# Which PSUM banks the self and cross scores of one item take in its first twenty steps

## The edit

A table worked out while the program is built gives each self and each cross exponential its bank, and the exponential that must be done before the bank is written again. In the steps of a stretch before step 20 in which there is an item s-2, all score tiles, self and cross in the order in which they are issued, take turns in banks 0, 6 and 1. In all other steps the self scores keep banks 0 and 1 by turns. In the last two stretches only cross scores are there, and they take turns in all three banks. The waits of PE on earlier exponentials follow from the same table: in the rotation each tile waits for the tile three before it.

```diff
--- before.py
+++ after.py
@@ -320,6 +320,20 @@
         def bank_a(n, a):
 
             return (BANK_B if n == 0 and a < POINTS - A_FROM else BANK_A)[a % 2]
+
+        EXP_BANK, EXP_FREED, held_b = {}, {}, {}
+        for s in range(N + 2):
+            turn = 0
+            for p in range(POINTS):
+                units = [("b_exp", 64 * s + p)] if item(s)[0] else []
+                cross = item(s - 2)[0] and p < 20
+                if cross and p % 5 < 4:
+                    units.append(("xb_exp", 16 * (s - 2) + p // 5 * 4 + p % 5))
+                for kind, u in units:
+                    bank = (BANK_B[0], BANK_2[0], BANK_B[1])[turn % 3] if cross else BANK_B[p % 2]
+                    turn += 1
+                    EXP_BANK[kind, u], EXP_FREED[kind, u] = bank, held_b.get(bank)
+                    held_b[bank] = (kind, u + 1)
 
         def front_banks(n):
 
@@ -786,14 +800,14 @@
                 act.wait_ge(S["b_ready"], u + 1)
                 if p % 4 == 0 and grp >= 2:
                     act.wait_ge(S["b_pv"], grp - 1)
-                a_.activation(GP[:, 4 * (grp % 2) + p % 4, :], PS[:, BANK_B[p % 2], :], ACT.Exp).then_inc(
+                a_.activation(GP[:, 4 * (grp % 2) + p % 4, :], PS[:, EXP_BANK["b_exp", u], :], ACT.Exp).then_inc(
                     S["b_exp"], 1)
 
             def cross_exp(n, h):
                 act.wait_ge(S["xb_ready"], 16 * n + h + 1)
                 if h % 4 == 0 and 4 * n + h // 4 >= 1:
                     act.wait_ge(S["xb_pv"], 4 * n + h // 4)
-                a_.activation(PX[0:NC, h % 4, :], PS[0:NC, BANK_2[0], :], ACT.Exp).then_inc(S["xb_exp"], 1)
+                a_.activation(PX[0:NC, h % 4, :], PS[0:NC, EXP_BANK["xb_exp", 16 * n + h], :], ACT.Exp).then_inc(S["xb_exp"], 1)
 
             def gelu(l, n, m):
                 act.wait_ge(S["ff_ps"], 4 * n + m + 1)
@@ -1079,6 +1093,12 @@
                     ins = t_.transpose(PS[:, dst, P * t:P * t + P], src_of(t), ident[:, :])
                 ins.then_inc(done, 1)
 
+            def bank_freed(before):
+
+                if before:
+                    used, count = before
+                    pe.wait_ge(S[used], count)
+
             def scores_of(n, p):
 
                 l, q, kt, g = 1 + n // B, QUADS[p // 16], p // 4 % 4, p % 4
@@ -1086,16 +1106,15 @@
                 i, j = hd % 2, PAIR[hd // 2]
                 if p % 32 == 0:
                     pe.wait_ge(half_rows(p // 32), 32 * (n + 1))
-                if u >= 2:
-                    pe.wait_ge(S["b_exp"], u - 1)
+                bank_freed(EXP_FREED["b_exp", u])
                 if u < 2:
                     pe.wait_ge(S["a_used"], POINTS - A_FROM)
                 if p in (BURST, BURST + 1) and n >= 2:
                     pe.wait_ge(S["ff_hid"], 4 * (n - 2) + 3 + p - BURST)
-                ins = mm(PS[:, BANK_B[p % 2], :], KSs[n % 2][:, j, P * kt:P * kt + P], QZs[n % 2][i][:, j, :],
+                ins = mm(PS[:, EXP_BANK["b_exp", u], :], KSs[n % 2][:, j, P * kt:P * kt + P], QZs[n % 2][i][:, j, :],
                          stop=l != 1)
                 if l == 1:
-                    ins = mm(PS[:, BANK_B[p % 2], :], identb[:, :], MBT[:, kt, :], start=False)
+                    ins = mm(PS[:, EXP_BANK["b_exp", u], :], identb[:, :], MBT[:, kt, :], start=False)
                 ins.then_inc(S["b_ready"], 1)
 
             def maxima_of(n, a):
@@ -1143,9 +1162,8 @@
                     pe.wait_ge(S["xa_rows"], 32 * (n + 1))
                     pe.wait_ge(S["f_q"], min(n + 4, N))
                     pe.wait_ge(S["f_k"], min(n + 4, N))
-                if u:
-                    pe.wait_ge(S["xb_exp"], u)
-                mm(PS[0:NC, BANK_2[0], :], KCZ[:, j, i, :], QX[:, j, :]).then_inc(S["xb_ready"], 1)
+                bank_freed(EXP_FREED["xb_exp", u])
+                mm(PS[0:NC, EXP_BANK["xb_exp", u], :], KCZ[:, j, i, :], QX[:, j, :]).then_inc(S["xb_ready"], 1)
 
             def cross_values(n, quad):
                 q = QUADS[quad]
```

## The computation

```python
self_out = _attn(q, k, v, attn_mask[None, None]).reshape(b, s, d) @ attn_out_W   # 512 queries x 512 keys
x = x + g_msa * self_out
xc = _ln(x, normc_w) * (1 + sc_x) + sh_x
qc = (xc @ cq_W).reshape(b, s, H, HD)
kc = (cond_tokens @ ck_W).reshape(b, LC, H, HD)                                  # LC = 77
vc = (cond_tokens @ cv_W).reshape(b, LC, H, HD)
cross = _attn(qc, kc, vc, cond_kv_mask[:, None, None, :]).reshape(b, s, d) @ co_W
x = x + g_x * cross
...
h = jax.nn.gelu(xm @ mlp_W1 + mlp_b1, approximate=True)
return x + g_mlp * (h @ mlp_W2 + mlp_b2)
```

## Where the time went without the edit

| | |
|---|---|
| median of three runs | 1772.38 us |
| profiled execution, its own time | 1770.63 us |
| its span | 1768.8 us |
| PE busy | 1393.7 us (79%) |
| DVE busy | 1127.2 us (64%) |
| ACT busy | 927.0 us (52%) |
| share of PE in the chain that ended last | 43% |
| self exponentials (ACT L789) | 768, mean 595 ns, 450.1 us |
| cross exponentials (ACT L796) | 192, mean 593 ns, 113.9 us |

### Profiler output for the unedited kernel

How to read it: one execution, slowest core, us unless ns; L and a number is a source line. 1 busy time by engine, 2 the same in 40 slices (tenths; PEclk the granted TensorE clock), 3 DMA queues, 4 the chain that set the end, 5 groups by cost and what they waited for, 6 DMA issues and landing times.

```text
span 1768.8 us, 29392 instructions
## 1 busy us (share of the span) xinstructions
PE 1393.7 (79%) x10426; PEld 622.4 (35%) x10550; DVE 1127.2 (64%) x4007; ACT 927.0 (52%) x1711; POOL 532.9 (30%) x678
## 2 busy tenths in 40 slices
PE   3456666757657899999999898989898989888655
PEld 3344444533323333333333333333333333333212
DVE  1468686865758677767676767676767676752221
ACT  0114454535521455566657666767576767676322
POOL 3153333341382432423214141414142424101200
PEclk9565656568757899999999999999999999999766
DMA  6241213010020202111202121211121212101100
GB/s 213 37 76 33 39 16 42 3 19 7 1 49 1 46 27 35 39 24 21 42 3 48 14 47 16 45 18 44 19 44 19 44 19 43 25 7 25 22 9 6
DMA packets 62194, 56.90 MB, mean 32 GB/s; under 512 B 26099, under 2 KB 56947, under 8 KB 61576
## 3 DMA queue, kind: packets, MB, share of 16 engines
q1 hardware_dynamic: 46544, 35.10, 11.2%
q0 software_dynamic: 14400, 15.66, 4.9%
q10 hardware_dynamic: 1104, 4.26, 0.7%
HBM read 9.06 MB, written 1.05 MB: 6 GB/s over the span
## 4 chain that ended last, share of the span: by engine, by line
PE 43%; DVE 12%; issue 8%; ACT 7%; POOL 5%; DMA 3%; another core or an unknown queue 2%; POOLq 0%; SPq 0%; DVEq 0%; ACTq 0%
PE PS L1019 39%; PE PS L1079 3%; DMA room<-room 3%; DVE minus_max L1719 3%; ACT hidden L796 2%; POOL room L741 2%; ACT probs L789 2%; DVE cross_minus_max L1894 1%; DVE ctx_keys_stacked L1716 1%; DVE out_normed L1699 1%; DVE stats L1687 1%; ACT x_normed L777 1%; POOL x_normed L585 1%; POOL room L589 1%
## 5 line engine op out<-in xcount | busy, mean ns | idle before, releaser
L789 ACT ACTIVATE probs<-PS 128x512 f32<-128x512 f32 x768 | 450.1, 595 | 332.6 <-PE PS L1019 268.4
L1719 DVE TENSOR_REDUCE minus_max<-PS 128x1 f32<-128x512 f32 x512 | 347.3, 687 | 201.4 <-PE PS L1019 198.9
L1019 PE MATMUL PS<-probs,values 128*32 128x256 f32 (+1 forms) x4096 | 277.7, 370 | 2.8 <-ACT probs L853 1.2
L557 POOL TENSOR_TENSOR rstd<-ve,minus_half 128x4 f32<-128x4 f32 x48 | 49.3, 1026 | 760.2 <-DVE ve L1694 759.8
L1716 DVE CUSTOM_DVE_ANT_0 ctx_keys_stacked<-PS,self_bias 128x512 bf16<-128x512 f32 x256 | 172.2, 688 | 99.0 <-PE PS L1019 77.9
L796 ACT ACTIVATE hidden<-PS 77x512 f32<-77x512 f32 x192 | 113.9, 593 | 78.2 <-PE PS L1019 77.7
L1019 PE MATMUL PS<-room 128*128 128x512 bf16 (+1 forms) x385 | 142.7, 384 | 7.1 <-DVE minus_max L1719 4.0
L1019 PEld LDWEIGHTS PS<-probs,values 128*32 128x32 f32 (+1 forms) x4096 | 88.0, 122 | 150.2 <-issue 95.8
L1019 PE MATMUL PS<-ctx_keys_stacked,room 128*128 128x154 bf16 (+1 forms) x640 | 74.0, 239 | 63.7 <-DVE cross_minus_max L1894 31.6
L1894 DVE TENSOR_REDUCE cross_minus_max<-PS 128x4 f32<-128x308 f32 x192 | 90.9, 473 | 44.9 <-PE PS L1019 41.7
L1019 PE MATMUL PS<-k_stacked,q_stacked 48*64 48x64 bf16 (+1 forms) x700 | 87.0, 278 | 38.1 <-issue 11.5
(11 more groups left out here) (220 smaller groups left out, 2469.8 us busy)
## 6 DMA issues: line engine op xcount, KB each, us to landing
room<-qk_parts SPq DMA_DIRECT2D x144, 32.0 KB
k_stacked<-qk_parts POOLq DMA_DIRECT2D x144, 32.0 KB, 3.3
room<-qk_parts POOLq DMA_DIRECT2D x144, 32.0 KB, 3.4
room<-room SPq DMA_DIRECT2D x72, 64.0 KB
room<-room POOLq DMA_DIRECT2D x72, 64.0 KB, 4.7
weights<-in_wpack ACTq DMA_DIRECT2D x1, 3200.0 KB
q_stacked<-qk_parts SPq DMA_DIRECT2D x48, 64.0 KB
k_stacked<-qk_parts SPq DMA_DIRECT2D x48, 64.0 KB
```

The costliest lines, as they stand in the source:

```text
L557: g.tensor_tensor(rstd_[:, :], ve_[:, :], mhalf[:, :], ALU.pow).then_inc(done, 1)
L789: a_.activation(GP[:, 4 * (grp % 2) + p % 4, :], PS[:, BANK_B[p % 2], :], ACT.Exp).then_inc(S["b_exp"], 1)
L1019: return t_.matmul(o, a, m, start=start, stop=stop, **kw)
L1719: v.tensor_reduce(mneg[:, t, 2 * j + i:2 * j + i + 1], PS[:, bank_a(n, a), :], AX.X, ALU.max, negate=True).then_inc(S["a_used"], 1)
```

## A guess before measuring

The prediction took the last stretch as bound by a serial score-exponential loop and the mixed stretches as loading both PE and ACT. Savings of 9 + 5 + 7 = 21 us gave 1751 us, range 1739 to 1762 us.

## On the chip

The kernel now needs 1.6% less time.

The kernel after takes 1741.12 us, the median of four runs (1738.6 to 1744.59), beside 1771.08 us for four runs of the kernel before. The ratio is 0.9841, with a 95% interval from 0.9813 to 0.9868: by the ratio 28 us faster, between 23 and 33. The profiled execution took 1738.6 us, its span is 1736.8 us, 32.0 us shorter than that of before.

What follows compares the result with a forecast made beforehand.

Steps and rivals of the forecast that it cites:

- the term for stretch 12: Stretch 12, same four groups with projections between: part of PE's 7.8 us idle in 26 us goes, taken as 5 us.
- The last stretch, 9 us: Last stretch, serial loop of score and exponential: three ACT idles of 0.73 us go per group, 2.2 us, four groups.
- The mixed stretches, 0.7 us each, 7 us: Ten mixed stretches, both engines loaded: 1 to 1.5 us each can go, some returns as waits; 0.7 us each kept.
- The floor of 1.1 us for two exponentials: Mixed stretches: two exponentials need at least about 1.1 us, so only about 0.1 us a step can go.
- The way to slower: Self scores in ten stretches: ACT's PSUM copies stall PE 0.6 us at four places, 24 us, ending at 1782; slower 0.04.

## Looking back

### Why the forecast of 1751 us held its range, and which terms missed

The program runs through 14 stretches. In stretches 2 to 11, the mixed ones, the first twenty steps write self scores and cross scores; in stretches 12 and 13 they write cross scores alone, four groups of four, with a cross value product behind each group. The forecast was 21 us less than before, from three terms: 9 us in the last stretch, 5 us in the stretch before it, 7 us in the ten mixed stretches. Measured were 28 us (23 to 33), a time of 1741.1 us, near the low end of the range of 1739 to 1762. The side and the mechanism of the last two stretches were right; the term for stretch 12 was mis-sized (5 us, measured 9.1), because a step was left out: nothing in the sum spoke of TensorE's granted clock.

**The main cause** is the loop of one PSUM bank in the last two stretches. Before, each cross score waited for the exponential of the one before it, so that a score, its exponential of 0.59 us and the handovers ran in series. Spread over three banks, in those two stretches alone, the kernel took 1752.6 us in place of 1771.4, which is 18.8 of the 28 us. At one and the same half clock the sixteen scores of the last stretch with their value products took 19.1 us in place of 28.8, so this part needs no change of clock.

The Trainium skill, in PSUM — Partial Sum Buffer, "PSUM bank collisions raise a hardware error", says that a TensorE write and a ScalarE read of the same partitions of one bank at the same time raise an error. By that rule the wait itself can't be left out; what other banks do is to let it be for an older tile. The trace agrees as far as it goes: with one bank PE's next score stands 0.68 us idle until the exponential ends; a collision was not tried.

**The last stretch, 9 us.** The forecast took three idles of 0.73 us on ACT out of each group of four. At the same clock the measured gain is 9.65 us, so this step was right. A group gained 2.53 us and not 2.2, as four exponentials without idles also overlap a little (2.04 us for four of 0.59), and the third group gave 0.48 us back to a PSUM copy that ACT does between its exponentials. In the profiled execution 2.2 us more came from the clock, which rose in the middle of the stretch. With three banks in the last two stretches alone it did not rise there, so this part varies from one execution to another or from one kernel to another; which, the runs don't tell.

**Stretch 12, 5 us.** The forecast took this from PE's 7.8 us of idle time in 26 us. Measured 9.1 us. This is the term that failed. With one bank as before, but two matmuls that nobody reads behind each cross score, which kept TensorE's clock at full, the stretch took 23.6 us in place of 27.9; with three banks, also at full clock, 18.8 us. So about 4.8 us are the loop, close to the forecast, and 4.35 us are the clock, which fell to half before and didn't after. The added matmuls may have cost some of it themselves, so 4.8 may be a little high: with three banks, one of them behind each score made this stretch 0.8 us longer. The row was there to be read: the window of 1640 to 1666 us had a PEclk of 0.67. I read the idle PE beside it and not the clock. The Trainium skill, in TensorE: Matmul & The Clock Gate, "Part 1: The HAM clock gate", says that the slow clock is the default and that activity of the array releases it. By that rule, breaking the loop packs PE and should give back clock as well; the trace of stretch 12 agrees, 0.69 before and 1.00 after. The last stretch does not: with three banks in the last two stretches alone PE was busy 15.43 of 19.14 us there, by the profile, and the clock stayed at 0.50.

**The mixed stretches, 0.7 us each, 7 us.** With three banks in the mixed stretches alone the kernel took 9.2 us less (6.2 to 12.2). By the traces 6.9 us of this are in the twenty steps, in the whole change too. The rests of the stretches, behind the twenty steps, give 2.6 us in the whole change and 3.1 us with the mixed stretches alone. Of the 2.6 us 1.4 are in stretch 7, whose rest had a granted clock of 0.97 before and 1.00 after. The forecast had nothing for these, and why the clock dips there stays open.

For the twenty steps the size was right, by luck, as its reason was not. I expected 1 to 1.5 us a stretch, of which some would return as a wait on VectorE or a DMA later. None did: where the clock was the same, the rest of a stretch took the same (59.9 us before and after in stretch 8). The floor of 1.1 us for two exponentials was too high too: four ready ones took 2.04 us, so one starts about 0.49 us after the other. The gain of the twenty steps is found in the five steps of a stretch in which two cross scores have no value product of self attention between them. There the cross score comes 0.41 us sooner (0.68 us behind the one before, not 1.09), and the self score behind it waits 0.2 us of its own, so that 0.24 us a step are kept, 1.2 us in five. The cross value products then give back 0.5 us of it, since they wait for exponentials that stand in line behind ACT's other work: in stretch 4 for 0.95 us in the first group, where it was 0.71, and for 0.26 us in the last, where it was none. That leaves 0.7 us.

**The way to slower**, 24 us of new stalls, was that a self score, which now waits for the tile three before it and not four, would stall PE at each of ACT's copies. It is there, but small and elsewhere: 0.2 us at five self scores a stretch, about 1 us a stretch and not 2.4, and the cross score ahead of each had gained more. At ACT's copies the self scores do not wait.

### What to carry to other kernels

Where one engine writes a PSUM bank that another reads, count the tiles in flight: with one bank the two engines take turns, and a second bank takes most of that away (8.2 of 9.65 us here), the third the rest. The gain is largest in the phases in which nothing else fills the gaps, at the end of a pipeline, and small in those where both engines are loaded already (0.7 us in 29), though ten of these made a third of the whole here. And when a change closes gaps on TensorE, read the granted clock of the stretch. Where it stands at half, the gaps' own time need not be the whole price, as in stretch 12; nor need closing them bring the clock back, as in the last stretch with three banks in the last two alone.

### What the runs showed of the hardware

The loop of the last stretch, with one bank, kept TensorE busy, by the profile, for 17.87 of 28.79 us, with no idle over 0.7 us within it, and ran at half clock from end to end. In stretch 12 of the kernel before the clock was at full when such work began and fell to half about 11 us later, though PE was never idle for a whole microsecond there. With three banks the same stretch has single idles of PE of up to 1.43 us and stayed at full: the longest idle does not tell the two apart. Two matmuls that nobody reads behind each score, about 0.43 us each at half clock from one start to the next, brought the clock back to full 4 us into the last stretch and made the whole kernel 15 us faster, with 32 matmuls of 128x512 more in each of the two stretches. That useless work can pay is worth knowing. The right order of the waits gets more without it, 18.5 us against 12.8 in the traces of the last two stretches and what follows; the times, 18.8 and 15 us less, agree in order, but their intervals overlap.
